# A two-layer graph network on one core: the last tiles are projected two to six slots sooner, and gathered for the second layer in smaller batches

## The chip, the core and the metric

The kernel runs on one core of a Trainium2 chip. The metric is the device time in microseconds of one execution; the median of three runs of the kernel before is 2298.2 us (2296.88 to 2299.24). TensorE (PE) multiplies, VectorE (DVE), ScalarE (ACT) and GpSimd (POOL) do the elementwise work, SyncE (SP) issues most transfers, POOL issues the gathers.

## The reference

There are 6250 nodes with 256 features and 206250 edges (`src`, `dst`, `edge_type_8`). Each of two layers normalises and clips the features, and adds what the neighbours send to the node.

```
h = max(layernorm(x), 0)
x = x + segment_sum((h @ W0[type].T)[src], dst) + b0            # 8 relations
h = max(layernorm(x), 0)
n[e] = dinv[src] * dinv[dst],  dinv = 1 / sqrt(degree + 1)       # with a self loop
x = x + leaky_relu(segment_sum(n * (h @ W1)[src], dst) + b1, 0.2)
```

The second layer starts from the first layer's result, tile by tile: a tile of nodes can only send its features on when its own first-layer sum is projected and normalised.

## The kernel before, in words

The nodes stand in 50 tiles of 128. After a prologue, `both_layers` runs both layers at once in one long list of **slots**. Each engine walks through the same slot numbers in its own queue and does in each what the class `Plan` gives it; semaphores keep the queues in step.

*First layer.* There are 539 lots of three times 128 edges, one per slot, 11 lots to a tile (`LOTS`). POOL gathers a lot's 384 rows with three indirect transfers (L1101) into a ring of seven lots, waiting for PE to have summed the lot seven before. ACT builds one-hot rows (L1340, L1348), PE sums a lot with twelve matmuls (`sum_lot`, L1601), DVE adds it to the tile's accumulator (L1418). When tile t's eleven lots are in, PE projects it with 1 + 32 matmuls in two parts (`project`, L1614 and L1617), in slots 11(t+1)+3 and 11(t+1)+7 (`PROJECT_AT`). Its chain of normalisation follows in three stages on DVE and ACT, at 11(t+1)+9, +10 and +11 (`chain_slots`; L1423 to L1444, L1312, L1318, L1320). One slot later SP stores the tile's new features in two transfers (`store`, L1130 and L1131). The last two tiles have no lots after them: they are projected in slots 539 and 541, and their chains are in slots 540 to 544.

*Second layer.* Before slot 320 (`counts_end`) the kernel also counts, for each pair of nodes, how many edges join them (`count`, L1631), and writes the counts to memory as bytes. The second layer's sum is then a dense product of counts and features. It is cut into **units** (g, b): group g of up to four tiles of receiving nodes (13 groups, the last of two tiles) and batch b of sending tiles. `BATCHES` gives the batches: eight of 5 tiles, then 3, 2, 2, 3. A batch's features are loaded once (`load_stash`, L1141) into one of two buffers. For each unit SP loads the counts (`load_counts`, L1157: 1024 runs of 64 bytes times the number of tiles in the batch), ACT widens them to floats one sending tile at a time (`widen`, L1333), PE multiplies each of the unit's two halves as one **piece** (`dense`, L1661: two matmuls per sending tile, 512 columns wide, 256 in the last group), and DVE adds each piece to the sums (`add_dense`, L1527).

*What sets the order.* `Plan` walks through the slots with a running estimate of PE's time and puts pieces into a slot while there is room (`PACE` is 3.85 us per slot). It puts at most two pieces into a slot below `tail` = 539 + `SEAM` and at most four above. A batch's units are free from the slot `stored`: 11·end + 18, where end is the number of tiles up to the batch's last; the last batch waits for slot 539 + `SEAM`. `place_counts` spreads the units over the buffers of counts: one buffer before slot 324, two before slot 543, four after. The first is `abuf`, the second lies over the keys, and the last two lie in the accumulator's memory, so that a first load into them waits in SP's queue for the last tile's projection:

```
                elif PL.count_buf[u] >= 2:
                    eng.wait_ge(s_proj, T)
```

SP's queue is in order: all that follows such a wait (stores of tiles, loads of stash and counts) stands behind it. SP issues a unit's load when its slot is at most four ahead and its batch is stored.

*The end.* When a group's last unit is added, its tiles are closed, two per slot (`fin`): PE projects (`project1`, L1680, four matmuls), DVE scales and clips (L1537, L1542), POOL adds the old features (L1108), SP loads those and stores the result (L1189, L1211 to L1216).

By these rules the kernel before has 156 units (312 pieces, 2600 dense matmuls) and 19 loads of stash. In slots 320 to 538 stand 195 pieces, from 539 on 45 pieces with 232 matmuls (212 of full width). In slots 451 to 527 they are 480 matmuls of full width and 60 of half; in slots 528 to 538 only 7 pieces (28 matmuls) have a batch that is stored. Batch 10 (two tiles) runs in slots 535 to 550, batch 11 (three tiles) in slots 550 to 563, and the closing pairs in slots 552 to 576.

Of the kernel before, what the change touches and what calls it, by code (L numbers as in the profile page):

```python
# [4 lines left out]
P = 128  # L5
# [16 lines left out]
BATCHES = (5, 5, 5, 5, 5, 5, 5, 5, 3, 2, 2, 3)  # L22
# [13 lines left out]
SEAM = 8  # L36
# [3 lines left out]
PROJECT_AT = (3, 7)  # L40
# [651 lines left out]

class Plan:


    def __init__(self, D):
# [24 lines left out]
        stored = [end * LOTS + 18 for _, end in D.batch]  # L721
# [6 lines left out]
        while todo or half or n < self.tail:  # L728
            pe = max(pe, n * PACE)
            if n < self.nlot:  # L730
                pe += 1.3 + 0.28 * len(self.win.get(n - LEAD, ())) + (3.45 if n >= LOTS and n % LOTS in PROJECT_AT else 0.0)
            elif n == self.nlot:
                pe += 14.0
            limit = (n + 1) * PACE + (3.0 if n < self.nlot else 0.0)
            while (half or todo) and pe + 1.2 <= limit and len(self.pieces.get(n, ())) < (2 if n < self.tail else 4):
# [60 lines left out]
    def place_counts(self):  # L796

        self.count_buf, self.count_before, self.count_turn = [], [], []
        last = {}
        turns = [0] * 4  # L800
        for u in range(len(self.units)):
            n = self.first_slot[u]
            allowed = 1 if n < self.counts_end + 4 else 2 if n < self.nlot + 4 else 4
            buf = min(range(allowed), key=lambda i: last.get(i, -1))
            self.count_buf.append(buf)
            self.count_before.append(last.get(buf))
            turns[buf] += 1
            self.count_turn.append(turns[buf])
            last[buf] = u
# [18 lines left out]
def both_layers(nc, D, V):  # L828
# [27 lines left out]
    with ExitStack() as ctx:  # L856
# [40 lines left out]
        abuf = sb("abuf", [P, UNIT], u8)  # L897
# [14 lines left out]
        abufs = (abuf[:, :], keys[:, 0:UNIT // 2].bitcast(u8), spare[:, 0:UNIT], spare[:, UNIT:2 * UNIT])  # L912
# [40 lines left out]
        s_ab = [sem(f"counts_in{i}") for i in range(4)]  # L953
# [105 lines left out]
        def chain_slots(t):  # L1059


            base = (t + 1) * LOTS + 9 if t < T - 2 else PL.nlot + 1 + 2 * (t - (T - 2))
            return base, base + 1, base + 2
# [47 lines left out]
        def _(eng):  # L1111
# [31 lines left out]
            def load_counts(u):  # L1143
# [5 lines left out]
                elif PL.count_buf[u] == 1:  # L1149
                    eng.wait_ge(s_cnt, D.nsub)  # L1150
                elif PL.count_buf[u] >= 2:
                    eng.wait_ge(s_proj, T)
                    eng.wait_ge(s_ring, ring_ops(SEGS))
# [436 lines left out]
        def _(eng):  # L1590
# [104 lines left out]
            for n in range(PL.slots):  # L1695
                if n < PL.nlot:
                    sum_lot(n)
                if n < PL.nlot and n >= LOTS and n % LOTS in PROJECT_AT:
                    project(n // LOTS - 1, PROJECT_AT.index(n % LOTS))
# [291 lines left out]
```

## Time and profile before

| | |
|---|---|
| median of three runs | 2298.2 us |
| the profiled execution, its own time | 2292.5 us |
| its span, from the first to the last instruction | 2290.7 us |
| PE, POOL, ACT, DVE busy | 87%, 72%, 70%, 53% of the span |
| mean granted TensorE clock | 0.956 of full speed |
| the chain that ended last, by engine | PE 59%, POOL 17%, issue 7%, ACT 5%, DMA 4%, DVE 3% |

The span and the row times are of one execution, which ran 5.7 us below the median of the runs; 1.8 us of its own time lie outside the span. Times in rows count from the span's start. "Busy" is the time an engine had an instruction under way; a matmul's end is modelled, so distances from start to start are the better price of a matmul. The number in brackets behind a row of the timeline is the idle time before it, with what ended it.

### The profile page before, as it was taken

Reading aid. Unit: us, or ns where it says so; the run is one execution under the profiler, and the core shown is the slowest. Engines: PE = TensorE matmul, PEld = TensorE weight load, DVE = VectorE, ACT = ScalarE, POOL = GpSimd, SP = SyncE. Lnnn points to the kernel's source line nnn. Section 1 sums busy time; section 2 is a strip of 40 time slices with the busy share of each in tenths; the row PEclk is TensorE's granted clock in tenths of the full one; section 3 lists DMA queues with packets and bytes.
Section 4 is the critical chain, followed back from the end, with each engine's and each line's share of the span. In section 5 each row is a group of like instructions: output and inputs, shape, how many; then the busy total and the mean of one; then the engine's idle time right before and its main releaser. Section 6 shows DMA issues by size and latency. Waiting matters only on the chain.

```text
span 2290.7 us, 44662 instructions
## 1 busy us (share of the span) xinstructions
PE 2002.0 (87%) x14354; PEld 1792.1 (78%) x14354; DVE 1221.0 (53%) x3510; ACT 1608.2 (70%) x3919; POOL 1639.5 (72%) x1740
## 2 busy tenths in 40 slices
PE   1467788788888898789899899999999999999897
PEld 1456677777788787778788789888888898988776
DVE  7446567657568666866756633223223232344267
ACT  4647677677878688778777877776767777676440
POOL 6577777777777777777777777777777777777414
PEclk9699998999999999999999999999999999999899
DMA  9435456556665665566665676655655555555465
GB/s 293 120 116 155 147 160 186 160 146 183 176 179 174 199 175 163 158 181 183 210 187 161 185 235 178 204 149 154 174 170 162 148 172 151 156 163 139 99 167 166
DMA packets 353088, 388.45 MB, mean 170 GB/s; under 512 B 217606, under 2 KB 273078, under 8 KB 352726
## 3 DMA queue, kind: packets, MB, share of 16 engines
q0 software_dynamic: 79072, 216.18, 32.7%
q1 hardware_dynamic: 228246, 124.11, 19.4%
q10 hardware_dynamic: 45536, 45.26, 5.9%
q8 instruction: 119, 1.95, 0.4%
q14 instruction: 115, 0.94, 0.1%
HBM read 307.65 MB, written 77.75 MB: 168 GB/s over the span
## 4 chain that ended last, share of the span: by engine, by line
PE 59%; POOL 17%; issue 7%; ACT 5%; DMA 4%; DVE 3%; ACTq 0%; DVEq 0%; SPq 0%; POOLq 0%
PE ps_slot L1601 20%; POOL rows_f L1101 15%; PE ps_slot L1661 13%; PE ps_proj L1617 12%; PE ps_aux L1661 9%; DMA rows_f<-table,idxT 3%; PE ps_slot L1631 3%; ACT staged_f L1277 1%; ACT wide_f L1333 1%; ACT gap_f L1340 1%; POOL recs_f L1089 1%; DMA abuf_f<-counts_d 1%; PE ps_slot L1680 1%; DVE hots_f L1497 1%; ACT acc_f L1263 1%
## 5 line engine op out<-in xcount | busy, mean ns | idle before, releaser
L1101 POOL DMA_INDIRECT rows_f<-table,idxT x1617 | 1534.3, 949 | 503.8 <-issue 473.4
L1601 PE MATMUL ps_slot<-onehot_f,rows_f 128*128 128x128 f32 x6468 | 864.8, 286 | 149.1 <-DMA rows_f<-table,idxT 120.3
L1601 PEld LDWEIGHTS ps_slot<-onehot_f,rows_f 128*128 128x128 f32 x6468 | 818.9, 199 | 184.1 <-DMA rows_f<-table,idxT 133.2
L1340 ACT ACTIVATE gap_f<-iota,keyT 128x128 bf16<-128x128 bf16 x1617 | 528.8, 395 | 77.0 <-ACT staged_f L1277 53.0
L1277 ACT ACTIVATE staged_f<-ps_slot 128x400 uint8<-128x400 f32 x800 | 345.4, 500 | 180.0 <-PE ps_slot L1631 179.7
L1494 DVE TENSOR_TENSOR hots_f<-ps_slot,keys_f 128x400 bf16<-128x400 bf16 x800 | 286.9, 359 | 297.3 <-PE ps_slot L1631 293.9
L1617 PE MATMUL ps_proj<-w0t,acc_f 128*128 128x256 f32 x1600 | 374.9, 389 | 0.0
L1348 ACT ACTIVATE onehot_f<-gap_f 128x384 f32<-128x384 bf16 x539 | 277.7, 515 | 100.5 <-PE ps_slot L1601 100.3
L1661 PE MATMUL ps_slot<-wide_f,stash_f 128*128 128x512 f32 (+1 forms) x1410 | 345.3, 390 | 0.9 <-ACT wide_f L1333 0.6
L1418 DVE TENSOR_TENSOR acc_f<-ps_slot,acc_f 128x256 f32 x539 | 228.0, 423 | 214.3 <-PE ps_slot L1601 147.6
L1617 PEld LDWEIGHTS ps_proj<-w0t,acc_f 128*128 128x128 f32 x1600 | 302.9, 194 | 44.9 <-issue 1.3
L1497 DVE TENSOR_TENSOR hots_f<-ps_slot,keys_f 128x512 bf16<-128x512 bf16 x800 | 332.3, 415 | 0.0
L1661 PE MATMUL ps_aux<-wide_f,stash_f 128*128 128x512 f32 x1190 | 310.6, 407 | 2.4 <-ACT wide_f L1333 2.4
L1661 PEld LDWEIGHTS ps_slot<-wide_f,stash_f 128*128 128x128 f32 x1410 | 247.0, 189 | 45.2 <-ACT wide_f L1333 1.4
L1333 ACT ACTIVATE wide_f<-abuf_f 128x512 fp32r<-128x512 uint8 (+1 forms) x404 | 217.7, 608 | 75.7 <-PE ps_slot L1661 56.0
L1631 PE MATMUL ps_slot<-hots_f 128*128 128x100 bf16 x3200 | 216.2, 211 | 55.4 <-ACT staged_f L1277 40.2
L1631 PEld LDWEIGHTS ps_slot<-hots_f 128*128 128x128 bf16 x3200 | 193.7, 115 | 80.4 <-issue 41.3
L1661 PEld LDWEIGHTS ps_aux<-wide_f,stash_f 128*128 128x128 f32 x1190 | 219.9, 194 | 44.9 <-issue 3.1
L1333 ACT ACTIVATE wide_f<-keys_f 128x512 fp32r<-128x512 uint8 (+1 forms) x215 | 116.9, 598 | 60.5 <-PE ps_slot L1661 58.1
L1527 DVE TENSOR_TENSOR sums_e_f<-ps_slot,sums_e_f 128x512 f32<-128x512 f32 x88 | 60.9, 692 | 162.1 <-PE ps_slot L1661 161.9
L1108 POOL TENSOR_TENSOR acc_f<-acc_f 128x256 f32<-128x256 f32 x50 | 37.2, 747 | 90.9 <-DVE acc_f L1542 85.5
L1263 ACT ACTIVATE acc_f<-ident 128x2048 f32<-128x2048 f32 x52 | 99.5, 1914 | 0.0
(156 smaller groups left out, 871.7 us busy)
## 6 DMA issues: line engine op xcount, KB each, us to landing
rows_f<-table,idxT POOLq DMA_INDIRECT x1617
abuf_f<-counts_d SPq DMA_DIRECT2D x66, 320.0 KB
stash_f<-table SPq DMA_DIRECT2D x15, 1280.0 KB, 9.0
table<-hs_f SPq DMA_DIRECT2D x50, 256.0 KB
keys_f<-counts_d SPq DMA_DIRECT2D x30, 320.0 KB
table<-xres SPq DMA_DIRECT2D x10, 640.0 KB, 6.7
acc_f<-x_d SPq DMA_DIRECT2D x50, 128.0 KB, 2.4
x_d<-xt_f SPq DMA_DIRECT2D x49, 128.0 KB
```

Source lines behind the costliest of these rows:

```text
L1101: eng.indirect_dma_start(rows0[:, k, c, :], None, V["table0"], bass.IndirectOffsetOnAxis(ap=idxT[:, n * LOT + c:n * LOT + c + 1], axis=0)) ...
L1277: eng.activation(staging[:, h % 2, :, (w % HSUB) * SUB:(w % HSUB + 1) * SUB], count_bank(w)[:, 0:SPAN * MW].rearrange("p (d t) -> p t d", ...
L1333: eng.activation(wide_of(i, u).rearrange("p (h c) -> p h c", c=HW), counts, ACT.Copy).then_inc(s_wide, 1)
L1340: last = eng.activation(gap[:, n % 2, c, :], iota[:, :], ACT.Abs, scale=-1.0, bias=V["key"][:, n * LOT + c:n * LOT + c + 1])
L1348: eng.activation(onehot[:, n % HOTS, :, :], gap[:, n % 2, :, :], ACT.Relu, scale=-1.0, bias=1.0).then_inc(s_oh, 1)
L1418: eng.tensor_tensor(win, part, win, ALU.add).then_inc(s_acc, 1)
L1494: eng.tensor_tensor(hot_m[:, w % NHOT, :, :].rearrange("p s (m q) -> p s m q", q=2), m_numbers.rearrange("p (m q) -> p m q", q=2).unsqueez ...
L1497: eng.tensor_tensor(hot_lo[:, w % NHOT, :, :], lo_numbers, lo_e[:, b % 2, k, :].unsqueeze(1).to_broadcast([P, P, SPAN]), ALU.is_equal).the ...
L1601: last = eng.matmul(o[:, b * W:(b + 1) * W], rows0[:, k, c, b * P:(b + 1) * P], onehot[:, n % HOTS, c, :], start=(c == 0), stop=(c == LOT ...
L1617: last = eng.matmul(ps_proj[:, 0:DF], acc[:, b * R + r, a:a + P], V["w0t"][:, r, b, :], start=False, stop=(r == R - 1 and b == NB - 1))
L1631: last = eng.matmul(o[:, j * MW:(j + 1) * MW], hot_lo[:, w % NHOT, :, j], hot_m[:, w % NHOT, j, :], start=True, stop=True)
L1661: last = eng.matmul(o, stash[:, k % 2, t, p * DF + half * P:p * DF + (half + 1) * P].bitcast(f32r), wide_of(w, u), start=(t == 0 and p == ...
```

## The change

Tiles from 30 to 47 are projected in slots 11(t+1)+1 and +3 and have their chains at +5, +6 and +7; earlier tiles stay where they were. The batches are now seven of 5, then 3, 2, 2, 2, 2, 1, 1, 2. The slot from which a batch is free is five slots behind its last tile's chain for late tiles and seven for the others, which for the others is the old number. `SEAM` falls from 8 to 6. Up to four pieces may stand in a slot from slot 320 on. `abuf` becomes two buffers, so that there are two buffers of counts before slot 324, three before slot 543, five after; the two in the accumulator's memory are now numbers 3 and 4.

```diff
-BATCHES = (5, 5, 5, 5, 5, 5, 5, 5, 3, 2, 2, 3)
+BATCHES = (5, 5, 5, 5, 5, 5, 5, 3, 2, 2, 2, 2, 1, 1, 2)
-SEAM = 8
+SEAM = 6
-PROJECT_AT = (3, 7)
+LATE_TILE = 30
+def project_at(t):
+    return (t + 1) * LOTS + (1 if t >= LATE_TILE else 3), (t + 1) * LOTS + (3 if t >= LATE_TILE else 7)
+def chain_at(t):
+    base = (t + 1) * LOTS + (5 if t >= LATE_TILE else 9)
+    return base, base + 1, base + 2
 class Plan:
...
-        stored = [end * LOTS + 18 for _, end in D.batch]
+        self.project = {n: (t, part) for t in range(D.tiles - 2) for part, n in enumerate(project_at(t))}
+        stored = [chain_at(end - 1)[2] + (5 if end > LATE_TILE else 7) for _, end in D.batch]
...
-                pe += 1.3 + 0.28 * len(self.win.get(n - LEAD, ())) + (3.45 if n >= LOTS and n % LOTS in PROJECT_AT else 0.0)
+                pe += 1.3 + 0.28 * len(self.win.get(n - LEAD, ())) + (3.45 if n in self.project else 0.0)
...
-            while (half or todo) and pe + 1.2 <= limit and len(self.pieces.get(n, ())) < (2 if n < self.tail else 4):
+            while (half or todo) and pe + 1.2 <= limit and len(self.pieces.get(n, ())) < (2 if n < self.counts_end else 4):
...
-        turns = [0] * 4
+        turns = [0] * 5
...
-            allowed = 1 if n < self.counts_end + 4 else 2 if n < self.nlot + 4 else 4
+            allowed = 2 if n < self.counts_end + 4 else 3 if n < self.nlot + 4 else 5
...
-        abuf = sb("abuf", [P, UNIT], u8)
+        abuf = sb("abuf", [P, 2, UNIT], u8)
...
-        abufs = (abuf[:, :], keys[:, 0:UNIT // 2].bitcast(u8), spare[:, 0:UNIT], spare[:, UNIT:2 * UNIT])
+        abufs = (abuf[:, 0, :], abuf[:, 1, :], keys[:, 0:UNIT // 2].bitcast(u8), spare[:, 0:UNIT], spare[:, UNIT:2 * UNIT])
...
-                elif PL.count_buf[u] == 1:
+                elif PL.count_buf[u] == 2:
                     eng.wait_ge(s_cnt, D.nsub)
-                elif PL.count_buf[u] >= 2:
+                elif PL.count_buf[u] >= 3:
                     eng.wait_ge(s_proj, T)
...
-                if n < PL.nlot and n >= LOTS and n % LOTS in PROJECT_AT:
-                    project(n // LOTS - 1, PROJECT_AT.index(n % LOTS))
+                if n in PL.project:
+                    project(*PL.project[n])
```

By the same rules the changed kernel has 195 units (390 pieces, the same 2600 matmuls) and 22 loads of stash. In slots 320 to 538 stand 265 pieces, from 539 on 53 pieces with 158 matmuls (144 of full width). In slots 451 to 527 they are 516 matmuls of full width and 56 of half; in slots 528 to 538 there are 30 pieces (60 and 10 matmuls), in the slots before 451 as many as before. Batch 12 (tile 46) runs in slots 532 to 538, with the last half of its last unit in 542; batch 13 (tile 47) in slots 543 to 549; batch 14 (tiles 48 and 49) in slots 549 to 557; the closing pairs stand in slots 550 to 574. The first two units of batch 13 use buffers 3 and 4.

## Rows read from the trace of the kernel before

**Rows 1.** Windows: stretch, us, PE, PEld, DVE, ACT, POOL busy, PEclk, DMA share, GB/s.

```profile
1400.00:1600.00 200.00, 200.00 (x1217) 178.46 (x1217) 60.26 (x145) 143.88 (x349) 151.25 (x161) 1.00 0.57 163
...
2120.00:2140.00 20.00, 14.04 (x70) 12.22 (x69) 4.19 (x13) 14.43 (x29) 15.12 (x17) 0.66 0.62 169
...
2160.00:2180.00 20.00, 19.00 (x90) 15.63 (x90) 5.31 (x20) 2.24 (x5) 0.00 (x0) 1.00 0.01 2
```

**Rows 2.** Waits of POOL over the whole span: us in total, times, longest.

```profile
POOL rows_f L1101 <- issue: 473.4, 1554, 0.3
...
POOL rows_f L1101 <- PE ps_slot L1601: 30.3, 63, 4.3
```

**Rows 3.** PE's waits from 1900 us; its timeline in slots 528 to 538.

```profile
PE ps_slot L1601 <- DMA rows_f<-table,idxT: 7.8, 5, 2.5
...
2121.15 1.50 PE L1601 MATMUL ps_slot<-onehot_f,rows_f 128*128 128x128 f32 x12
...
2124.71 1.87 PE L1601 MATMUL ps_slot<-onehot_f,rows_f 128*128 128x128 f32 x12 [2.05 <-DMA rows_f<-table,idxT]
...
2128.00 2.93 PE L1601 MATMUL ps_slot<-onehot_f,rows_f 128*128 128x128 f32 x12 [1.43 <-DMA rows_f<-table,idxT]
...
2133.42 2.93 PE L1601 MATMUL ps_slot<-onehot_f,rows_f 128*128 128x128 f32 x12 [2.49 <-DMA rows_f<-table,idxT]
...
2136.60 5.16 PE L1617 MATMUL ps_proj<-w0t,acc_f 128*128 128x256 f32 x16
```

**Rows 4.** PE's timeline behind the last lot.

```profile
2163.53 7.17 PE L1617 MATMUL ps_proj<-w0t,acc_f 128*128 128x256 f32 x32
...
2171.46 7.17 PE L1617 MATMUL ps_proj<-w0t,acc_f 128*128 128x256 f32 x32
...
2181.93 1.17 PE L1661 MATMUL ps_aux<-wide_f,stash_f 128*128 128x512 f32 x4 [2.37 <-ACT wide_f L1333]
...
2200.99 1.52 PE L1661 MATMUL ps_aux<-wide_f,stash_f 128*128 128x512 f32 x6
```

**Rows 5.** SP's timeline behind the last projection.

```profile
2178.66 0.37 SPq L1157 DMA_DIRECT2D acc_f<-counts_d  x1
...
2187.15 0.53 SPq L1130 DMA_DIRECT2D table<-hs_f  x1
...
2190.59 0.45 SPq L1141 DMA_DIRECT2D stash_f<-table  x1
```

**Rows 6.** PE's timeline at the end; DVE's L1537 from 2254.5 us.

```profile
2253.32 2.75 PE L1680 MATMUL ps_slot<-acc_f,sums_e_f 128*128 128x256 f32 x12
...
2256.78 2.75 PE L1680 MATMUL ps_slot<-acc_f,sums_e_f 128*128 128x256 f32 x12
...
L1537 DVE SCALAR_TENSOR_TENSOR acc_f<-ps_slot,dinv,acc_f x20: 471/472/477, 2254.6 to 2280.4; 128x256 f32<-128x256 f32 x20
...
L1537 DVE SCALAR_TENSOR_TENSOR acc_f<-ps_proj,dinv,acc_f x6: 470/472/474, 2257.9 to 2278.7; 128x256 f32<-128x256 f32 x6
```

**Rows 7.** PE's timeline: a piece of five tiles, then two of two.

```profile
1654.83 2.54 PE L1661 MATMUL ps_slot<-wide_f,stash_f 128*128 128x512 f32 x10
...
1657.21 1.50 PE L1601 MATMUL ps_slot<-onehot_f,rows_f 128*128 128x128 f32 x12
...
2074.12 1.17 PE L1661 MATMUL ps_slot<-wide_f,stash_f 128*128 128x512 f32 x4
...
2075.13 1.07 PE L1661 MATMUL ps_aux<-wide_f,stash_f 128*128 128x512 f32 x4
...
2076.04 1.50 PE L1601 MATMUL ps_slot<-onehot_f,rows_f 128*128 128x128 f32 x12
```

**Rows 8.** DMA, 2178.6 to 2188.6 us: busy tenths, queue; last three stash landings.

```profile
DMA  0000379999996999996999999977999960002799
...
q1 hardware_dynamic: 7800, 1.72, 83.2%
...
DMA to landing us min/median/max: 3.9/4.1/5.4
```

More of the change, by code:

```diff
@@ L952, in both_layers @@
         s_cw = [sem(f"counts_out{i}") for i in range(2)]
-        s_ab = [sem(f"counts_in{i}") for i in range(4)]
+        s_ab = [sem(f"counts_in{i}") for i in range(5)]
         s_wide = sem("counts_widened")
@@ L1059, in chain_slots @@
         def chain_slots(t):
-            base = (t + 1) * LOTS + 9 if t < T - 2 else PL.nlot + 1 + 2 * (t - (T - 2))
+            if t < T - 2:
+                return chain_at(t)
+            base = PL.nlot + 1 + 2 * (t - (T - 2))
             return base, base + 1, base + 2
```

## The prediction

> **What bounds the kernel now.** I read the windows first. From 1400 us on PE is busy without a gap at the full clock, while DVE is busy for 60 of 200 us and ACT for 144 [rows 1]. So up to lot 528 PE's work sets the pace. POOL's gathers come next: over the whole kernel POOL waited 30.3 us for PE, 63 times; at its usual 0.30 us between two gathers (473.4 us over 1554) 18.9 us of that is spacing, and 11.4 us is real waiting [rows 2]. POOL and PE are therefore almost level, and who is late changes with the work that the plan gives PE. PE's own waits and timeline then show where it changes. In slots 528 to 538 PE has summed all that is gathered and waits five times, 7.8 us, for rows [rows 3]. The clock falls with it: the granted clock is 0.66 in 2120 to 2140 us [rows 1], a mean of its two levels, 1.2 and 2.4 GHz; a lot that takes 1.50 us takes 2.93 us twice and 1.87 us once, and half a projection takes 5.16 us [rows 3] instead of 3.59, half of 7.17 [rows 4]. Against the full clock that is 0.37 + 2 x 1.43 + 1.57 = 4.8 us. PE thus loses 7.8 + 4.8 = 12.6 us there, while the dense product still has 232 matmuls to do behind the last lot.
>
> Behind the lots come the two last projections, then a seam. I count from Z = 2178.66 us, where SP's queue is let go by the end of the last projection [rows 5]. PE multiplies the next unit at Z + 3.3 and batch 11 from Z + 22.3 [rows 4]. The dense part ends with a pair of closings at 2253.32, Z + 74.7 [rows 6], and the span at Z + 112.0. In the last stretch the 26 closings left start at DVE from 2254.6 to 2280.4 us, 25 steps of 1.03 us, though PE projects four closings in 3.46 us, 0.865 each [rows 6]: there the closing itself is the limit, not PE.
>
> **Work moved ahead of the last lot.** 232 matmuls behind the last lot become 158: 68 of full width and 6 of half width move forward. A five-tile piece costs 2.38 us from start to start for 10 matmuls, and two pieces of two tiles 1.92 us for 8 [rows 7]: 0.24 each either way, so cutting five into two costs PE nothing. I take 0.24 and 0.12: 16.3 + 0.7 = 17.0 us. No row shows a single-tile piece. At best it costs what its matmuls cost; at worst each of batch 12's 25 pieces pays the 0.1 us by which a piece followed by another (1.01) exceeds one followed by a lot (0.91) [rows 7], 2.5 us. The two-tile pieces are nearest and pay about half of that: 18.3 us, with 17.0 and 19.5 as ends.
>
> **What hides it.** By lot 528 the changed plan has given PE 36 full and 4 fewer half matmuls, 8.2 us more, so that PE arrives there with gathered lots waiting, and 32 full and 10 half matmuls follow within eleven slots. Both the waits and the fall of the clock have their cause in PE running dry, so all 12.6 us are filled. The last lot then ends 18.3 - 12.6 = 5.7 us later than before (4.4 to 6.9). POOL may wait a little more on the ring; that costs nothing while PE has work.
>
> **The earlier projections** move 2 and 4 slots ahead on PE, the chain 4 slots on DVE and ACT, the two store transfers 4 slots on SP; no instruction is added. On SP they pass count loads that are issued four slots ahead. On PE the projection now waits for the tile's last lot at DVE one full slot after PE summed it, and DVE is busy for under a third of the time [rows 1]; I take nothing. If DVE were late, PE's pieces and the lots behind would stand in the queue, up to a slot each time; no such wait is among those I read. The 70 further pieces ahead of the last lot are as many DVE additions, covered by the same idle DVE. Three more stash loads have 15 us from issue to use and land in 3.9 to 5.4 us [rows 8]. The second early buffer of counts works where PE is not waiting on loads; nothing, either way.
>
> **The seam.** Batch 13's first two units use buffers 3 and 4, so SP again stands until Z, with the stores of tiles 48 and 49 and every later load behind it. PE has one half piece left, and starts batch 13 at Z + 3.3, as before. 24 pieces of 0.48 us and 2 of half width make 12.0 us: it is through at Z + 15.3. Batch 14 needs tile 49's store and then its stash. Before, seven count loads and the stores took 7800 packets and 83.2% of ten microseconds, 8.3 us of all engines; work began about 1.2 us behind the first issue, store 49 was issued at Z + 8.5 and the stash load at Z + 11.9 [rows 5, 8]. Now twelve count loads, the second layer's weights and stores 48 and 49 are ahead of it. A load is 1024 packets as before, with half the bytes. At the mean packet it costs 1.09 us, which is the upper end; by bytes alone 8.3 us times 64 KB of 1.72 MB, 0.3 us. The packet count did not change, so I take a value nearer the upper end, 0.82. The rest moves as much as before's stores and about a third more; 7 x 0.82 leaves 2.6 us for those, so 3.0. The queue is through at 1.2 + 9.8 + 3.0 = 14.0, the stash load goes out at Z + 14.3 and takes 4.1 us (median of rows 8); the first unit's counts stand behind it and are widened, and PE starts batch 14 near Z + 19.2. The wait of 3.9 us is what takes the place of the old starvation.
>
> **The end.** 24 pieces at 0.96 and two halves are 24.0 us; 16 closings stand between them, 13.8 us at 0.865: Z + 57.0. Now 34 closings are left where 26 took 112.0 - 74.7 = 37.3 us; eight more at 1.03 make 45.6. The span ends at Z + 102.6, 9.4 us sooner than before, with Z 5.7 us later.
>
> **The sum.** 9.4 - 5.7 = 3.7 us less for the profiled execution (2292.5 us, span 2290.7). It lies 5.7 us under the median of the runs; the difference is taken off the median: 2298.2 - 3.7 = 2294.5 us. A measurement of this kernel can tell about 0.2%, 4.6 us, from no change, so my forecast is no measurable change, on the fast side.
>
> **Rivals.** *The seam's transfers are in time.* If a count load of 64-byte runs costs 0.5 us or less, the stash is there when batch 13 ends, and 3.9 us more are won: 2290.6; with the lower price of the pieces 2289.3. For it: bytes are halved. Against it: the DMA digits stand at 9 for most of the ten microseconds [rows 8] with only seven loads. Chance 0.34.
>
> *The seam's transfers are later still, and the clock falls.* At 1.09 us per load the queue is through at Z + 17.3 and PE starts batch 14 near Z + 22.5, 3.3 us later than in the sum: 2297.8. PE is then idle for 7 us, and a wait of such a kind cost 4.8 us of low clock in rows 3; with the upper price of pieces, 1.2 us more, it is 2303.8, slower. It decides once batch 14 starts later than about Z + 22. Against it: after the 2.37 us wait at the seam before, the next pieces ran at full speed [rows 4]. Chance 0.12. The Trainium skill, DMA: Bandwidth & Descriptors, section Specifications, gives 512 B as the least transfer for line rate and so speaks against loads in runs of 64 B; by that rule halving the bytes saves nothing, and the sum would be 2297.8. The Trainium skill, TensorE: Matmul & The Clock Gate, section HAM oscillation, says that waits put PE back to the half clock; the trace agrees, with 0.66 where PE starved, and by it the low clock is paid whenever the seam's wait is long.
>
> *Nothing is hidden.* If single-tile units arrive too slowly (one widening each, three buffers), PE waits for ACT instead of for rows, and the moved 18.3 us all push the last lot: 2298.2 + 18.3 - 9.4 = 2307.1. ACT, busy for 144 of 200 us before, has the same number of widenings in all, which speaks against it. Chance 0.07. That leaves 0.47 for the forecast, whose own range is 2293.6 to 2299.
>
> **How the numbers follow.** Faster by over 0.2% is the first rival, 0.34; within it the forecast, 0.47; slower the other two, 0.19. The range, 2289 to 2303, reaches from the first rival's low end over the forecast nearly to the second's price; it leaves out the last rival and part of the second.
>
> **What would show it.** PE's waits for rows in the last eleven slots gone, granted clock 1.00 there; the last projection's end 4 to 7 us later; a wait of PE before batch 14 of 2 to 6 us, with the stash load issued at 12 to 17 us behind the last projection; the 34 closings at about 1.03 us. I am wrong if PE waits for ACT in slots 532 to 538, if the clock falls at the seam, or if the closings run at PE's 0.865.

## The result and the profile after

The changed kernel takes 2294.5 us in the median of 13 runs (2291.4 to 2297.9), the kernel before 2298.5 us beside it (13 runs, 2295.8 to 2302.9): ratio 0.9980, 95% interval 0.9972 to 0.9987. That is 4.0 us less, where 3.7 were forecast. It is just under the 4.6 us that were called measurable; with this many runs the interval leaves 1 out all the same.

The two profiled executions say the opposite at first sight: span 2292.2 us after, 2290.7 before. So the first question is where they part. PE starts lot 340, behind the first phase and ahead of every matmul that the change moves, at these times (timeline of PE, before, then after; columns as in [rows 3]):

```profile
1426.64 1.50 PE L1601 MATMUL ps_slot<-onehot_f,rows_f 128*128 128x128 f32 x12
```

```profile
1430.78 1.50 PE L1615 MATMUL ps_slot<-onehot_f,rows_f 128*128 128x128 f32 x12
```

PE is 4.1 us later there already. From lot 340 on, the kernel before takes 2290.7 - 1426.6 = 864.1 us, the changed one 2292.2 - 1430.8 = 861.4. The experiments show that the 4.1 us are scatter of the first phase, and that the time from lot 340 to the end repeats within 1.5 us. All comparisons of profiles below start at lot 340.

The starvation of [rows 3] is gone. PE's waits from 2100 us to the end, after (us in total, times, longest), hold no wait for rows:

```profile
PE ps_slot L1675 <- ACT wide_f L1347: 2.9, 1, 2.9
PE ps_aux L1675 <- ACT wide_f L1347: 2.0, 1, 2.0
```

And the windows of slots 528 to 538, after, have PE busy without a gap at full clock, where [rows 1] had 14.04 of 20 us at 0.66:

```profile
2120.00:2140.00 20.00, 20.00 (x121) 17.51 (x120) 11.22 (x20) 17.70 (x38) 15.15 (x16) 1.00 0.68 164
2140.00:2160.00 20.00, 20.00 (x130) 17.87 (x129) 9.70 (x25) 10.88 (x26) 15.13 (x16) 1.00 0.63 123
```

Behind the last projection (Z = 2186.5 us) PE's timeline after reads:

```profile
2189.64 1.16 PE L1675 MATMUL ps_slot<-wide_f,stash_f 128*128 128x512 f32 x4 [2.87 <-ACT wide_f L1347]
...
2200.48 0.71 PE L1675 MATMUL ps_aux<-wide_f,stash_f 128*128 128x512 f32 x2
2201.03 1.93 PE L1675 MATMUL ps_slot<-wide_f,stash_f 128*128 128x512 f32 x6
2202.87 0.70 PE L1675 MATMUL ps_aux<-wide_f,stash_f 128*128 128x512 f32 x2
2203.42 1.69 PE L1675 MATMUL ps_slot<-wide_f,stash_f 128*128 128x512 f32 x6
2207.08 1.16 PE L1675 MATMUL ps_aux<-wide_f,stash_f 128*128 128x512 f32 x4 [1.97 <-ACT wide_f L1347]
2208.08 4.50 PE L1675 MATMUL ps_slot<-wide_f,stash_f 128*128 128x512 f32 x12
```

Batch 13 starts at Z + 3.1 and is through at 2205.1, 15.5 us later. From 2200.48 to 2202.87 four pieces of two matmuls take 2.39 us, 0.60 each; their matmuls alone are 0.48. After a wait of 1.97 us batch 14 starts at Z + 20.5, and the three pieces behind its first take 4.50 us, where they take 2.9 at full clock (2.89 in the version with the earlier chain, below). The windows of two us, after, name both causes:

```profile
2191.00:2193.00 2.00, 2.00 (x7) 1.41 (x6) 2.00 (x5) 1.73 (x5) 0.00 (x0) 0.53 0.91 85
...
2197.00:2199.00 2.00, 2.00 (x8) 1.05 (x8) 2.00 (x4) 0.19 (x1) 0.00 (x0) 1.00 0.97 147
2199.00:2201.00 2.00, 2.00 (x8) 0.89 (x6) 2.00 (x5) 1.15 (x2) 0.00 (x0) 1.00 0.62 162
...
2207.00:2209.00 2.00, 1.92 (x7) 1.51 (x8) 0.69 (x1) 2.00 (x5) 0.00 (x0) 0.80 1.39 148
2209.00:2211.00 2.00, 2.00 (x7) 1.52 (x6) 0.69 (x1) 2.00 (x6) 0.00 (x0) 0.50 0.78 104
2211.00:2213.00 2.00, 2.00 (x9) 1.65 (x8) 1.08 (x2) 1.46 (x4) 0.00 (x0) 0.85 0.92 200
```

From 2197 to 2201, as in every window from 2191 to 2205, DVE (the third busy time of a row) is busy for 2.00 of 2.00 us. The granted clock (the last column but two), a mean of the two levels 1.2 and 2.4 GHz, is 0.53 behind the start of batch 13, 1.00 from 2195 us on, then 0.80, 0.50 and 0.85 behind the start of batch 14. The same windows of before, from 2176 to 2192 us, all have 1.00; in the second profile of before they do not, as the paragraph on the clock at the seam shows.

SP's timeline at the seam, after, answers to [rows 5]. SP stands until Z, issues store 49 at Z + 10.1 and the stash load at Z + 14.7. The stash lands at Z + 18.8; what ends PE's wait comes behind it, the counts of batch 14's first unit, for which ACT's widening waits (last line, of ACT's timeline):

```profile
2186.56 1.00 SPq L1171 DMA_DIRECT2D acc_f<-counts_d  x2
...
2196.66 1.52 SPq L1144 DMA_DIRECT2D table<-hs_f  x1
...
2201.25 0.37 SPq L1155 DMA_DIRECT2D stash_f<-table  x1
...
2206.31 1.15 ACT L1347 ACTIVATE wide_f<-keys_f 128x512 fp32r<-128x512 uint8 x2 [4.41 <-DMA keys_f<-counts_d]
```

The last pair of closings behind a dense piece starts at 2245.51, Z + 59.0, and the end is at Z + 105.7 (Z + 112.1 before). From 2246 on DVE is what is full. First the window, then DVE's groups of lines in it:

```profile
2246.00:2281.00 35.00, 32.42 (x135) 23.34 (x133) 33.87 (x67) 0.00 (x0) 23.40 (x32) 1.00 0.74 222
```

```profile
L1556 DVE SCALAR_TENSOR_TENSOR acc_f<-acc_f 128x256 f32<-128x256 f32 x33 | 20.7, 627 | 1.1
L1551 DVE SCALAR_TENSOR_TENSOR acc_f<-ps_slot,dinv,acc_f 128x256 f32<-128x256 f32 x25 | 11.8, 472 | 0.0
```

33.87 of 35.00 us busy, 0.47 + 0.63 = 1.10 us for the two instructions of a closing.

### The profile page after: what moved, and what is told of

Its sections match the earlier page's. It is cut to its first block, busy times and chain, and to the rows that moved or that the text cites. A ratio compares the mean times of both kernels' runs of the same rounds, so it can differ in the third digit from the quotient of the medians.

```text
span 2292.2 us, 44980 instructions
## 1 busy us (share of the span) xinstructions
PE 2004.2 (87%) x14354; PEld 1790.2 (78%) x14354; DVE 1267.4 (55%) x3588; ACT 1609.2 (70%) x3919; POOL 1638.7 (71%) x1740
## 3 DMA queue, kind: packets, MB, share of 16 engines
q1 hardware_dynamic: 267318, 124.11, 20.3%
## 4 chain that ended last, share of the span: by engine, by line
PE 63%; POOL 12%; ACT 6%; issue 6%; DMA 4%; DVE 4%; ACTq 0%; SPq 0%; DVEq 0%; POOLq 0%
PE ps_slot L1615 22%; PE ps_slot L1675 13%; PE ps_proj L1631 13%; POOL rows_f L1115 11%; PE ps_aux L1675 10%; PE ps_slot L1645 3%; DMA rows_f<-table,idxT 3%; ACT staged_f L1291 2%; ACT gap_f L1354 1%; ACT wide_f L1347 1%; PE ps_slot L1694 1%; POOL recs_f L1103 1%; DMA abuf_f<-counts_d 1%; DVE hots_f L1511 1%; ACT acc_f L1277 1%
## 5 line engine op out<-in xcount | busy, mean ns | idle before, releaser
L1615 PE MATMUL ps_slot<-onehot_f,rows_f 128*128 128x128 f32 x6468 | 867.0, 286 | 144.9 <-DMA rows_f<-table,idxT 116.3
L1362 ACT ACTIVATE onehot_f<-gap_f 128x384 f32<-128x384 bf16 x539 | 277.8, 515 | 112.2 <-PE ps_slot L1615 111.9
L1675 PE MATMUL ps_slot<-wide_f,stash_f 128*128 128x512 f32 (+1 forms) x1406 | 351.6, 393 | 2.9 <-ACT wide_f L1347 2.9
L1347 ACT ACTIVATE wide_f<-abuf_f 128x512 fp32r<-128x512 uint8 (+1 forms) x484 | 262.3, 606 | 89.7 <-PE ps_slot L1675 71.1
L1541 DVE TENSOR_TENSOR sums_e_f<-ps_slot,sums_e_f 128x512 f32<-128x512 f32 x115 | 78.1, 688 | 177.6 <-PE ps_slot L1675 177.1
L1347 ACT ACTIVATE wide_f<-keys_f 128x512 fp32r<-128x512 uint8 (+1 forms) x150 | 81.7, 596 | 29.9 <-PE ps_slot L1675 20.5
```

Source lines behind the costliest of these rows:

```text
L1347: eng.activation(wide_of(i, u).rearrange("p (h c) -> p h c", c=HW), counts, ACT.Copy).then_inc(s_wide, 1)
L1362: eng.activation(onehot[:, n % HOTS, :, :], gap[:, n % 2, :, :], ACT.Relu, scale=-1.0, bias=1.0).then_inc(s_oh, 1)
L1615: last = eng.matmul(o[:, b * W:(b + 1) * W], rows0[:, k, c, b * P:(b + 1) * P], onehot[:, n % HOTS, c, :], start=(c == 0), stop=(c == LOT ...
L1675: last = eng.matmul(o, stash[:, k % 2, t, p * DF + half * P:p * DF + (half + 1) * P].bitcast(f32r), wide_of(w, u), start=(t == 0 and p == ...
```

## The experiments

Eleven runs followed. The table is read from the profiles: the start of lot 340, the end Z of the last projection, PE's first piece of the last batch, the end of the span. Each expectation was written before its run. "Free buffers" and "chain earlier" are explained at their experiments.

| kernel | lot 340 | Z less lot 340 | last batch less Z | end less Z | end less lot 340 | ratio to before, 95% |
|---|---|---|---|---|---|---|
| before | 1426.6 | 752.0 | 19.6 | 112.1 | 864.1 | |
| before, second profile | 1433.2 | 751.9 | 20.6 | 113.3 | 865.2 | |
| changed | 1430.8 | 755.8 | 20.5 | 105.7 | 861.4 | 0.9980 (0.9972 to 0.9987) |
| changed, second time | 1429.7 | 755.8 | 20.9 | 105.8 | 861.6 | 0.9985 (0.9976 to 0.9994) |
| one early buffer | 1431.1 | 755.8 | 21.6 | 106.0 | 861.8 | 0.9986 (0.9977 to 0.9994) |
| earlier projections alone | 1428.3 | 756.2 | 17.0 | 112.2 | 868.5 | 1.0008 (0.9997 to 1.0018) |
| batches alone | 1428.6 | 752.3 | 30.3 | 113.7 | 866.0 | 1.0000 (0.9991 to 1.0009) |
| last batch of three | 1429.9 | 755.8 | 14.2 | 111.2 | 867.0 | one run |
| free buffers | 1425.7 | 755.8 | 20.3 | 107.0 | 862.8 | 0.9985 (0.9976 to 0.9994) |
| chain earlier | 1432.1 | 755.8 | 19.7 | 102.1 | 857.9 | 0.9966 (0.9956 to 0.9975) |
| chain earlier, second time | 1422.8 | 755.8 | 19.5 | 103.6 | 859.4 | 0.9964 (0.9952 to 0.9977) |
| free buffers, chain earlier | 1431.2 | 755.8 | 21.0 | 104.4 | 860.2 | 0.9978 (0.9969 to 0.9987) |
| the same, narrow additions | 1426.3 | 755.8 | 21.3 | 105.1 | 860.9 | one run |

For before the last batch is batch 11, and it starts at Z + 19.6. The prediction has Z + 22.3, and the expectation of the earlier projections rests on that; both read the first row that holds nothing but batch 11 [rows 4]. Its first two pieces stand in the row ahead of it, in which four matmuls of 256 columns and twelve of 512 are merged:

```profile
2197.76 3.39 PE L1661 MATMUL ps_slot<-wide_f,stash_f 128*128 128x256 f32 x16
```

### The first phase: scatter or the second early buffer

The kernel before, profiled again:

> The kernel before, unchanged, profiled once more. In the changed kernel's profile PE and POOL were 4 to 5 us later than in the profile of before already at lot 340 (gather of lot 320 ended at 1340.5 us and not at 1335.5), ahead of every moved matmul. Theory A, that is the scatter of the first phase: this profile puts the same gather anywhere from 1335 to 1341 us, and the span follows it. Theory B, it is the second early buffer of counts: this profile puts it at 1335 to 1336 us again.

And the changed kernel with one early buffer:

```diff
-            allowed = 2 if n < self.counts_end + 4 else 3 if n < self.nlot + 4 else 5
+            allowed = 1 if n < self.counts_end + 4 else 3 if n < self.nlot + 4 else 5
```

> The changed kernel with one count buffer instead of two for the units of the first phase; nothing else differs. Theory A, the second early buffer is worth nothing either way, as forecast: 2294.5 us, within 1.5 us of the changed kernel (ratio to before 0.998), and no shift that goes with it at lot 340. Theory B, the second buffer lets count loads run into the gathers of the first phase and costs the 4 to 5 us seen at lot 340: 2290 us, ratio 0.9963, and the gather of lot 320 ends near 1335.5 us.

The second profile of before reaches lot 340 at 1433.2 us, 6.6 us later than the first, and the gather of lot 320 ends at 1342.2 instead of 1335.5. Its rest takes 865.2 us against 864.1. One early buffer takes 861.8 us from lot 340, the changed kernel 861.4, and the ratios are alike (0.9986 and 0.9980). Theory A holds twice: the same kernel is 6.6 us apart at lot 340 in two executions (the gather even ends 1.2 us behind the range that theory A gave), and the second early buffer is worth nothing either way.

### The two halves of the change

The earlier projections and the added buffers, with the old batches, seam and limit of pieces:

```diff
-BATCHES = (5, 5, 5, 5, 5, 5, 5, 3, 2, 2, 2, 2, 1, 1, 2)
+BATCHES = (5, 5, 5, 5, 5, 5, 5, 5, 3, 2, 2, 3)
-SEAM = 6
+SEAM = 8
-... len(self.pieces.get(n, ())) < (2 if n < self.counts_end else 4):
+... len(self.pieces.get(n, ())) < (2 if n < self.tail else 4):
```

> The earlier projections and the added buffer alone, with the old batches, the old seam and the old limit of two pieces per slot: 40 matmuls of full width move from behind the last lot into slots 528 to 538, 9.6 us at 0.24. Common to both theories: they fill starvation (12.6 us of it), so the last projection's end Z stays where it was, within 1 us apart from the scatter of the first phase. Theory A, the end is bound by the chain from the last projection over the store and the stash load to batch 11, not by the number of matmuls: batch 11 starts at Z + 20 to 22 as before (Z + 22.3), PE waits there for 7 to 10 us, and the whole is 2296.5 us, 1 to 2 us under before (ratio 0.9993). Theory B, each matmul moved comes off the end: Z + 102.8, 2289 us (ratio 0.996).

It is no faster (ratio 1.0008, 0.9997 to 1.0018), and neither theory had it right. Z did move, by 4.2 us, because the starvation was hardly filled. PE's timeline near slot 529 of this version:

```profile
2124.07 1.60 PE L1615 MATMUL ps_slot<-onehot_f,rows_f 128*128 128x128 f32 x12 [1.07 <-DMA rows_f<-table,idxT]
2130.96 2.93 PE L1615 MATMUL ps_slot<-onehot_f,rows_f 128*128 128x128 f32 x12 [5.29 <-DMA rows_f<-table,idxT]
...
2134.14 3.92 PE L1631 MATMUL ps_proj<-w0t,acc_f 128*128 128x256 f32 x16
```

PE waits 1.07 and 5.29 us for rows, 6.4 of the 7.8 us of before, and the window from 2120 to 2140 us has the granted clock at 0.83. The 40 moved matmuls come behind these waits: slots 451 to 528 have the same 540 matmuls as before, so PE still arrives with nothing gathered ahead of it. Filling a wait takes work *ahead* of it. Besides, POOL's last gather ends 730.9 us behind lot 340 here, 1.9 us later than in before (729.0), so the rows themselves came later. At the other end, batch 11 starts sooner (Z + 17.0 instead of Z + 19.6), behind 7.8 us of waits, and the end stays at Z + 112.2. Of the 9.6 us that left the dense part 5.1 came back as waiting, most of it for the last stash, as theory A had it, with batch 11 earlier than it said; a granted clock of 0.50 from 2200 to 2206 us took another part.

The new batches, seam and limit of pieces with the old projections:

```diff
-LATE_TILE = 30
+LATE_TILE = 60
```

> The new batches, seam and limit of pieces with the old times of the projections: 194 matmuls behind the last lot in 71 pieces, where the changed kernel has 158 in 53 and the kernel before 232 in 45; 82 matmuls in slots 528 to 538, but PE has 16 fewer than before in slots 451 to 528. Common to both theories: PE still waits for rows for 5 to 8 us near slot 529, as with the earlier projections alone, because nothing is added ahead of it. Theory A, the single-tile pieces behind Z are bound by DVE's additions at 0.60 us: 44 of them take 26 us, batch 14 starts near Z + 30, and the whole is 2299 to 2302 us, no faster than before (866 to 869 us from lot 340 to the end; before 864.1 and 865.2). Theory B, a single-tile piece costs its matmuls (0.48 us): batch 14 starts near Z + 25, 2295 to 2297 us, 861 to 863 us from lot 340.

By the profile theory A holds, on its low side: from lot 340 it takes 866.0 us, and 44 single-tile pieces behind Z put batch 14 at Z + 30.3. The ratio is 1.0000; the median, 2296.1 us, lies in theory B's range, beside 2297.6 for before. What both theories had in common did not come true: PE waits for rows for 4.2 us in all, and three of the four waits come near 2105 us, six lots ahead of slot 529. Single pieces at DVE's pace, in PE's timeline of this version:

```profile
2201.62 0.70 PE L1675 MATMUL ps_aux<-wide_f,stash_f 128*128 128x512 f32 x2
2202.17 1.93 PE L1675 MATMUL ps_slot<-wide_f,stash_f 128*128 128x512 f32 x6
2204.01 0.71 PE L1675 MATMUL ps_aux<-wide_f,stash_f 128*128 128x512 f32 x2
```

Four pieces in 2.39 us, 0.60 each. Each half of the change alone gains nothing; together they bring about 3 us from lot 340. Only together do they put 32 matmuls more into slots 451 to 528 and leave 26 single pieces behind Z rather than 44.

### What the single-tile batch at the seam brings

```diff
-BATCHES = (5, 5, 5, 5, 5, 5, 5, 3, 2, 2, 2, 2, 1, 1, 2)
+BATCHES = (5, 5, 5, 5, 5, 5, 5, 3, 2, 2, 2, 2, 1, 3)
```

> The changed kernel with its last two batches, of one and two tiles, made one of three (tiles 47 to 49): the same 158 matmuls behind the last lot, in 27 pieces instead of 53, so 26 additions fewer on DVE, but nothing for PE to do between Z and the arrival of the last stash. 28 closings are left behind the dense part instead of 34 to 36. Theory A, the single-tile batch pays for its additions because it covers the wait for tile 49's stash: PE is idle from Z to Z + 15 to 17, the dense part takes the 54 us that it took behind batch 11's start with the earlier projections alone, the closings 41 us, and the end is at Z + 110 to 112 (it was Z + 105.7), 866 to 868 us from lot 340. Theory B, the additions of the single-tile pieces cost more than the cover brings: the end is at Z + 103 or sooner, 859 us or less from lot 340. Common to both: Z itself, 755.8 us behind lot 340, does not move.

Theory A holds: the end is at Z + 111.2, 5.5 us later. PE's timeline of this version has one wait for all of it:

```profile
2199.84 4.86 PE L1675 MATMUL ps_slot<-wide_f,stash_f 128*128 128x512 f32 x12 [13.97 <-ACT wide_f L1347]
```

PE is idle for 13.97 us, and then 12 matmuls take 4.86 us, at low clock. The stash load goes out at Z + 7.6 here, with no count loads ahead of it. So batch 13, though its pieces take 3.5 us more than their matmuls, covers more than it costs.

### What sets the start of batch 14

The first twelve units of batch 13 kept to the buffers that are free before Z:

```diff
-            allowed = 2 if n < self.counts_end + 4 else 3 if n < self.nlot + 4 else 5
+            allowed = 2 if n < self.counts_end + 4 else 3 if n < self.nlot + 10 else 5
```

> The changed kernel with the first twelve units of batch 13 kept to the three count buffers that are free before the last projection, so that SP's queue does not stand until Z with the stores and loads behind it. Theory A, that stand is the price of the seam: the first units' counts are widened before Z, PE's idle 2.9 us at Z goes, the stash load is issued by Z + 12 instead of Z + 14.7, batch 14 starts by Z + 17.5 instead of Z + 20.5, and the whole is 2291.5 us (ratio 0.997). Theory B, batch 13 is bound by its 26 DVE additions of 0.60 us and the stash by tile 49's store, which comes at Z + 10 whatever SP does: batch 14 starts at Z + 19 to 20.5 and the whole is 2293.5 to 2294.5 us (ratio 0.998).

Theory B holds for the seam; the median, 2292.9 us, is a little under its range. PE's timeline and SP's of this version:

```profile
2182.48 0.61 PE L1675 MATMUL ps_aux<-wide_f,stash_f 128*128 128x512 f32 x2
...
2196.53 1.70 PE L1675 MATMUL ps_slot<-wide_f,stash_f 128*128 128x512 f32 x6
2201.74 2.05 PE L1675 MATMUL ps_aux<-wide_f,stash_f 128*128 128x512 f32 x4 [3.51 <-ACT wide_f L1347]
2203.58 4.64 PE L1675 MATMUL ps_slot<-wide_f,stash_f 128*128 128x512 f32 x12
```

```profile
2191.44 1.46 SPq L1144 DMA_DIRECT2D table<-hs_f  x1
...
2195.96 0.37 SPq L1155 DMA_DIRECT2D stash_f<-table  x1
```

PE goes on at Z = 2181.5 with gaps of 0.6 us at most, and batch 13 is through at Z + 16.7 instead of Z + 18.6; but store 49 is issued at Z + 10.0 and the stash load at Z + 14.5 as without it, and the wait before batch 14 grows to 3.51 us. Batch 14 starts at Z + 20.3, 0.3 us sooner. The idle time has only changed its place.

Next, the chains of tiles 48 and 49 in the slots of their projections. In the changed kernel tile 49's square root (L1326) stands on ACT behind widenings that wait for count loads, and its stores on SP behind count loads that wait for widenings.

```diff
-            base = PL.nlot + 1 + 2 * (t - (T - 2))
-            return base, base + 1, base + 2
+            base = PL.nlot + 2 * (t - (T - 2))
+            return base, base, base
```

> The changed kernel with the three steps of the chain of tiles 48 and 49 put into the slot of their projection (slots 539 and 541) instead of the three slots behind it, so that ACT and DVE do them ahead of the widenings and additions of the seam and SP has the two stores three slots sooner in its order; the first units still use the buffers that are free only at Z. Theory A, what sets batch 14's start is tile 49's chain, store and stash load in their places in the in-order queues: store 49 is issued by Z + 7 (it was Z + 10.1), the stash load by Z + 11.5 (Z + 14.7); but batch 13 still starts at Z + 3 to 4.5 and is bound by DVE for 15.5 us, so batch 14 starts at Z + 19 to 20 and only about 1 us is gained: 2293.5 us, 861 us from lot 340 to the end. Theory B, the DMA queues are full (digits of 9) and set the stash whatever the order is: store 49 may be issued sooner but lands as late, batch 14 starts at Z + 20.5 and nothing is gained: 2294.5 us.

And both edits:

> Both together: the first twelve units of batch 13 in the free buffers, and the chain of tiles 48 and 49 in the slots of their projections. Alone, the free buffers moved PE's idle time from Z to the wait before batch 14 (batch 14 at Z + 20.25, as without). Theory A, two paths run side by side from Z, batch 13 with its 26 additions of 0.60 us (15.5 us) and tile 49's chain, store and stash load, and only shortening both helps: store 49 by Z + 6.5, stash load by Z + 10.5, batch 14 starts at Z + 16 to 17, the wait before it is under 1 us, the clock does not fall there, and the whole is 4 us under the changed kernel: 2290.5 us, 857.5 us from lot 340 to the end (it was 861.4). Theory B, full DMA queues set the stash: batch 14 at Z + 19 to 20.5, 2293.5 to 2294.5 us.

The earlier chain alone brings more than theory A gave it: ratio 0.9966 (0.9956 to 0.9975). SP's timeline of this version, then PE's, then its windows:

```profile
2193.07 0.52 SPq L1144 DMA_DIRECT2D table<-hs_f  x1
...
2201.49 0.44 SPq L1155 DMA_DIRECT2D stash_f<-table  x1
```

```profile
2191.98 1.48 PE L1675 MATMUL ps_slot<-wide_f,stash_f 128*128 128x512 f32 x4 [3.86 <-ACT wide_f L1347]
...
2205.77 1.69 PE L1675 MATMUL ps_slot<-wide_f,stash_f 128*128 128x512 f32 x6
2207.61 1.17 PE L1675 MATMUL ps_aux<-wide_f,stash_f 128*128 128x512 f32 x4
2208.62 2.89 PE L1675 MATMUL ps_slot<-wide_f,stash_f 128*128 128x512 f32 x12
```

```profile
2207.00:2209.00 2.00, 1.85 (x8) 1.46 (x9) 1.96 (x5) 2.00 (x5) 0.00 (x0) 1.00 1.35 141
2209.00:2211.00 2.00, 2.00 (x11) 1.65 (x10) 1.56 (x3) 2.00 (x5) 0.00 (x0) 1.00 0.71 102
```

Store 49 goes out at Z + 5.2, but the stash load only at Z + 13.6 (theory A had Z + 11.5): nine loads of counts and weights stand between them on SP, and from Z to the stash load's issue SP waits 2.7 us in six waits for widenings. Batch 14 starts at Z + 19.7, 0.8 us sooner, as theory A had it. What it left out: batch 13 starts 1.0 us later (its wait is 3.86 us), so PE now reaches batch 14 without a wait, and the clock stays at 1.00 there. Twelve matmuls take 2.89 us where the changed kernel took 4.50. Batch 14's start to the last dense matmul takes 35.2 us instead of 36.9, and what follows it 47.2 instead of 48.3; in the second profiles it is 48.8 against 48.1, so only the first of these two gains repeats.

With both edits batch 14 starts at Z + 21.0, half a microsecond behind theory B's range, and for neither theory's reason. Tile 49's chain now stands on ACT ahead of the widenings of the units whose counts had come early, so PE is idle for 3.9 us at Z all the same. 860.2 us from lot 340: better than the changed kernel by 1.3, worse than the earlier chain alone.

To see whether DVE sets batch 13's pace, the version with both edits was run with additions of 64 columns for that batch:

```diff
-                    eng.tensor_tensor(to, dense_bank[PL.bank[i]][:, 0:n], to, ALU.add).then_inc(s_da, 1)
+                    m = 64 if PL.units[u][1] == D.batches - 2 else n
+                    eng.tensor_tensor(to[:, 0:m], dense_bank[PL.bank[i]][:, 0:m], to[:, 0:m], ALU.add).then_inc(s_da, 1)
```

> The version with both, in which DVE adds only the first 64 of the 512 columns of each piece of batch 13; the rest of batch 13's part of the dense product is left out of the sums. Every PE instruction, load and wait stays. Theory A, batch 13 takes 15.5 us because DVE's additions bound it: now it takes 12 to 12.5 us (24 pieces at 0.48 and two halves), and batch 14 then waits for its stash or starts up to 3 us sooner. Theory B, batch 13 is bound by the loads or widenings of its units (64-byte runs): it still takes 15 to 15.5 us.

PE's timeline of this version, in the stretch with full clock:

```profile
2193.29 0.62 PE L1676 MATMUL ps_aux<-wide_f,stash_f 128*128 128x512 f32 x2
2193.75 1.52 PE L1676 MATMUL ps_slot<-wide_f,stash_f 128*128 128x512 f32 x6
2195.11 0.62 PE L1676 MATMUL ps_aux<-wide_f,stash_f 128*128 128x512 f32 x2
...
2199.69 1.17 PE L1676 MATMUL ps_slot<-wide_f,stash_f 128*128 128x512 f32 x4 [1.70 <-ACT wide_f L1347]
```

Four pieces in 1.82 us, 0.455 each instead of 0.60: theory A is right about the pace. But the batch is not through sooner: it takes 16.1 us, against 15.7 with the full additions. PE runs into a wait of 1.70 us for widened counts, the granted clock over the batch is 0.84 against 0.89, and batch 14 starts at Z + 21.3. So DVE's additions set the pace of the pieces, but they are not shown to set the length of the batch; behind them stand the loads, a little way off, and theory B has that part.

### The version with the earlier chain against the changed kernel

> The changed kernel once more, on the same chip as the version with the earlier chain. Ratio to before 0.998; from lot 340 to the end 861.4 us within 0.7 us, however long the first phase takes; two falls of the granted clock behind Z, at the start of batch 13 and at the start of batch 14.

> The version with the earlier chain of tiles 48 and 49 once more. If its gain of 3.5 us behind Z is its own and not the scatter of a run: 857.9 us within 0.7 us from lot 340 to the end, one fall of the granted clock only (at batch 13, none at batch 14), and a median 3 to 5 us under that of the changed kernel (ratio to before 0.9965). If it was scatter: the two are within 1.5 us of each other.

Run together on one chip, the changed kernel has 2293.2 us (12 runs) and the earlier chain 2286.7 (6 runs), beside 2296.6 for before. The intervals of the ratios, 0.9976 to 0.9994 and 0.9952 to 0.9977, overlap by 0.0001, those of the first pair (0.9972 to 0.9987, 0.9956 to 0.9975) by 0.0003. The clock behaves as expected at batch 14, with no fall with the earlier chain and a fall to 0.60 and 0.54 without it; at batch 13 the changed kernel showed no fall this time, and the batch still took 15.6 us, so the fall there had cost nothing beside DVE's additions. The wait ahead of it was the same, 2.84 us and 2.87. From lot 340 the earlier chain takes 859.4 us, not 857.9: the expectation of 0.7 us was too narrow, and the gain on the changed kernel that the profiles show is 2.1 to 3.7 us. The medians, 6.5 us apart in this comparison, show more; why is open, since the edit touches nothing ahead of slot 539. By the medians the version is faster than both kernels.

## Why the prediction was right

The sum came out: 3.7 us forecast, 4.0 and 3.4 us in the two comparisons of medians, and 3.1 us in the profiles from lot 340 (861.5 against 864.6, means of two each). That it came out so near is in part luck: Z moved 1.9 us less than forecast and the stretch behind Z gained 2.4 us less, and the two errors nearly cancel.

**Starvation filled: right.** No wait for rows, granted clock 1.00 in slots 528 to 538. That the plan must bring PE to lot 528 with lots in hand is shown by the earlier projections alone, which moved 40 matmuls and still starved. But the account of this loss has one step too many: 7.8 us of waiting and 4.8 of low clock were added as two prices. In the second profile of before PE waits 8.9 us in the same five places, the clock is low for less time (0.74 instead of 0.66 in the 20 us around the waits), and Z comes at the same 751.9 us behind lot 340. In both the rows set the end: POOL's last gather ends 729.0 and 728.7 us behind lot 340 (in the changed kernel 729.0 too), and PE starts the last lot 4.3 and 4.5 us behind it. A fall of the clock there only takes the place of waiting. In the changed kernel PE starts the last lot 8.4 us behind the last gather, without a wait: now PE's work sets it.

**Moved work: 1.9 us too dear.** The step "nearest and pay about half of that: 18.3 us" failed. Z moved by 3.8 us, not 5.7 and not within 4.4 to 6.9. With no extra per piece the sum is 17.0 - 12.6 = 4.4, so a single-tile piece ahead of the last lot costs its matmuls and no more. The other 0.6 is not scatter, since Z less lot 340 repeats within 0.1 us. An estimate that fits: at the 0.455 us for two matmuls that the narrow additions showed, the 68 and 6 matmuls cost 16.2 us, and 16.2 - 12.6 = 3.6.

**Batch 13, "24 pieces of 0.48 us and 2 of half width make 12.0 us": wrong.** It took 15.5 and 15.6 us. The price of the matmuls was right (0.455 to 0.48), but DVE needs 0.60 us per addition and each single-tile piece has one. The prediction had looked at DVE's share ahead of the last lot, where it is idle for two thirds, and did not ask at what rate pieces come behind Z. That the additions are the only limit is not shown: with narrow ones the batch took 16.1 us.

**The stash load at Z + 14.3: right to 0.4 us (14.7; 15.3 the second time, 1.0 off), its reason only in part.** A half-width load was taken at 0.82 us, between 0.3 and 1.09. From 2187.5 to 2192 us the queue moves nothing else; the DMA rows of that stretch, after (packets and bytes, then the queue's share of 16 engines):

```profile
DMA packets 6632, 0.42 MB, mean 93 GB/s; under 512 B 6632, under 2 KB 6632, under 8 KB 6632
## 3 DMA queue, kind: packets, MB, share of 16 engines
q1 hardware_dynamic: 6632, 0.42, 99.9%
```

16 x 4.5 us x 0.999 / 6632 = 10.8 ns a packet, 0.69 us a load of 1024. The DMA engines are full there, so volume counts. But the order of the queues counts too: store 49's data were ready at 2193.8 and its issue came at 2196.7, and with the earlier chain the store left 4.9 us sooner and the stash load 1.1. The second rival counted in part twice: at 1.09 us a load the seven loads of before leave 0.7 us for the rest of that stretch, and it kept the 3.0 us that go with 0.82 a load. With 0.9 in their place it would have put batch 14 near Z + 20.4 and not Z + 22.5 (an estimate by its own terms). The Trainium skill, DMA: Bandwidth & Descriptors, section Specifications, gives 512 B as the least transfer for line rate. The trace agrees for the 64-byte runs, with 93 GB/s from full engines, against 243 GB/s from 2180.2 to 2183.2 us before, where the store of a tile ran beside loads.

**Batch 14 at Z + 19.2 after a wait of 3.9 us: 20.5 after 2.0.** Later by 1.3 us, with less waiting because batch 13 ended later. That the stash chain and not batch 13 set it is shown by the free buffers, where batch 13 ends 1.9 us sooner and batch 14 starts 0.3 us sooner.

**The clock at the seam: wrong.** It was named as what would refute the forecast if it fell, and it fell behind the start of batch 14, though that start was sooner than the Z + 22 from which the second rival was to decide. It cost 2 us x (0.20 + 0.50 + 0.15) = 1.7 us, far from the rival's 4.8. The argument against it, that a wait of 2.37 us before had left the clock alone [rows 4], was one row, and the second profile of the same kernel speaks the other way. PE waits 2.51 us there, goes on at 2188.54, and the clock falls:

```profile
2190.00:2192.00 2.00, 2.00 (x6) 1.31 (x6) 0.90 (x2) 1.77 (x4) 0.00 (x0) 0.50 1.06 266
2192.00:2194.00 2.00, 2.00 (x8) 1.62 (x7) 1.62 (x3) 2.00 (x5) 0.00 (x0) 0.72 0.77 119
```

So the seam of before has the fall in one execution of two, and with it batch 11 starts at Z + 20.6 instead of Z + 19.6. Over the 13 profiles the waits for the seam's first unit that came with a fall, in the wait or within 2 us behind it, are 2.51, 2.73, 2.87, 2.90, four of 3.9 and one of 13.97 us; those without are 2.37, 2.68 and 2.84. Ahead of the last batch waits of 1.97, 2.15, 2.99, 3.51 and 5.06 us came with a fall, two of 1.2 us and starts without a wait did not. The length of the wait does not decide alone. The Trainium skill, TensorE: Matmul & The Clock Gate, section HAM oscillation, has waits put PE back to the half clock. The falls agree with that, and the three seams without one do not; what separates them was not tried.

**The dense part and the closings: near.** From batch 14 to the last pair of closings 38.4 us against 37.8, of which 1.7 is the low clock. 34 closings took 46.7 us against 45.6; DVE is the limit, as argued, at 1.10 us rather than 1.03.

**Earlier projections and second early buffer at nothing: right** for the buffer. The projections add no cost of their own that shows in the changed kernel, where PE waits for nothing but 0.6 us of its own issue between 2100 us and Z; alone they put POOL's last gather 1.9 us later.

So of the rivals, "in time" and "nothing hidden" are out; "later, and the clock falls" came half true, with the clock but a third of its price. The gain is 7.0 us behind Z (112.7 to 105.8, means of two) less 3.8 ahead of it.

## What to carry to other kernels

Work that is to fill a wait must be in place before the wait begins; moved in behind it, 40 matmuls bought nothing. Cutting a batch finer keeps the matmuls but adds one accumulation per piece: compare the rate of pieces in the stretch where they land with the slowest engine that handles each, not with its share over the whole. At a seam, look first at the serial chain that everything waits for, and give it the front of every in-order queue on its way; here that alone made the kernel faster than the changed one, though the stash load left only 1.1 us sooner and a good part of the gain is the fall of the clock that did not come.

## What the runs showed of the hardware that was not expected

DVE's second closing instruction (L1556) takes longer when POOL works beside it. Before POOL starts it takes 0.42 us, beside POOL's addition 0.65. DVE's timeline after, then POOL's:

```profile
2245.37 0.42 DVE L1556 SCALAR_TENSOR_TENSOR acc_f<-acc_f 128x256 f32<-128x256 f32 x1
...
2246.23 0.65 DVE L1556 SCALAR_TENSOR_TENSOR acc_f<-acc_f 128x256 f32<-128x256 f32 x1
```

```profile
2245.87 0.72 POOL L1122 TENSOR_TENSOR acc_f<-acc_f 128x256 f32<-128x256 f32 x1 [1.77 <-DVE acc_f L1556]
```

That is 0.23 us of the 1.10 that a closing costs at the end. In each of the 13 profiles the instructions of this line that no addition of POOL overlaps (8 to 15 of 50) take 0.42 us, and those that one overlaps 0.65 to 0.66 in the median; POOL's work was not varied. The Trainium skill, GPSIMD Engine Reference, section 1. Specifications, has GpSimd share its way to SBUF with a VectorE instruction that has two SBUF inputs. L1556 has two, and these rows agree. The other surprise is the scatter: lot 340 was reached anywhere from 1422.8 to 1433.2 us in 13 profiles, more than twice the gain under study.
